# The order in which one DMA queue transposes the probabilities of an attention kernel

### What does this kernel compute?

```python
h = _layernorm(x) * (1 + ca) + sa            # x: 1 x 2048 x 512
q, k, v = (einsum('bpm,hmd->bphd', h, W) + b for W, b in ...)   # 16 heads of 128
logits = einsum('bqhd,bkhd->bhqk', q, k) / sqrt(128)            # causal mask
attn = einsum('bhqk,bkhd->bqhd', softmax(logits), v)
x = x + ga * (einsum('bqhd,hdm->bqm', attn, O_w) + O_b)
h = _layernorm(x) * (1 + cb) + sb
x = x + gb * moe(h)      # 64 routed experts, 4 per token, and 2 shared ones
```

### Which lines change?

In `turn_probs(h, j, 0)`, the first two row tiles, all `p_hi` transposes of the groups are issued and then all of `p_lo`. In `turn_probs(h, j, 1)`, the last two, the order is hi 0, hi 1, lo 0, lo 1, and from group 2 on hi and lo of a group. After the change the last two row tiles go group by group: hi 0, lo 0, hi 1, lo 1, and so on. For block 3, the `p_lo` transpose of the first two row tiles of group 3 (the last group) is no longer issued with those of the other groups, but right ahead of the two last transposes of group 3. The number of transposes, their sizes, and every consumer's wait stay as they are.

```diff
-            def turn_probs(h, j, r):
-                wait_alone(p_hi, h * NT + (TB * j + 2 * r + 2))
+            def turn_first_rows(h, j):
+
+                wait_alone(p_hi, h * NT + (TB * j + 2))
                 for g in range(j + 1):
-                    if r == 0:
-                        n = groups_before(j) + g
-                        wait_alone(pv_group, slot_free(n, h))
-                    turn_pair(h, j, r, g, 0)
-                    if r == 1 and g == min(1, j):
+                    wait_alone(pv_group, slot_free(groups_before(j) + g, h))
+                    turn_pair(h, j, 0, g, 0)
+                wait_alone(p_lo, h * NT + (TB * j + 2))
+                for g in range(min(j + 1, QB - 1)):
+                    turn_pair(h, j, 0, g, 1)
+
+            def turn_last_rows(h, j):
+                wait_alone(p_hi, h * NT + (TB * j + 4))
+                for g in range(j + 1):
+                    if g == QB - 1:
+                        turn_pair(h, j, 0, g, 1)
+                    turn_pair(h, j, 1, g, 0)
+                    if g == 0:
                         wait_alone(p_lo, h * NT + (TB * j + 4))
-                        for gg in range(g + 1):
-                            turn_pair(h, j, r, gg, 1)
-                    if r == 1 and g > 1:
-                        turn_pair(h, j, r, g, 1)
-                if r == 0:
-                    wait_alone(p_lo, h * NT + (TB * j + 2))
-                    for g in range(j + 1):
-                        turn_pair(h, j, r, g, 1)
+                    turn_pair(h, j, 1, g, 1)
```

More of the change, by code:

```diff
@@ L508, in stage @@
             def stage(h, j, prev, nxt):
-                turn_probs(h, j, 0)
-                turn_probs(h, j, 1)
+                turn_first_rows(h, j)
+                turn_last_rows(h, j)
                 if j == 0:
@@ L531, in _ @@
                 load_wo(hd)
-            turn_probs(H - 1, 1, 0)
+            turn_first_rows(H - 1, 1)
             for hd in range(3, 6):
                 load_wo(hd)
-            turn_probs(H - 1, 1, 1)
+            turn_last_rows(H - 1, 1)
             store_at(H - 1, 0)
@@ L539, in _ @@
                 load_wo(hd)
-            turn_probs(H - 1, 2, 0)
+            turn_first_rows(H - 1, 2)
             for hd in range(9, 12):
                 load_wo(hd)
-            turn_probs(H - 1, 2, 1)
+            turn_last_rows(H - 1, 2)
             store_at(H - 1, 1)
```

### What did one profiled run look like?

How to read it: one execution, slowest core, us unless ns; L and a number is a source line. 1 busy time by engine, 2 the same in 40 slices (tenths; PEclk the granted TensorE clock), 3 DMA queues, 4 the chain that set the end, 5 groups by cost and what they waited for, 6 DMA issues and landing times.

```text
span 2159.0 us, 33337 instructions
## 1 busy us (share of the span) xinstructions
PE 2045.3 (95%) x10121; PEld 1522.3 (71%) x10121; DVE 1384.6 (64%) x3219; ACT 1105.9 (51%) x1638; POOL 387.2 (18%) x411
## 2 busy tenths in 40 slices
PE   6899999999999999999999999999999989999997
PEld 3667677676676676766766766767887768777775
DVE  7677686686685866866867768655644843333365
ACT  3566565575575755755756657542424134444310
POOL 5211010110110100101101101434000122222264
PEclk9999999999999999999999999999999999999998
DMA  6488787787878877878788878895532069999664
GB/s 210 93 152 164 149 160 153 151 160 159 161 153 161 160 152 151 159 154 161 151 165 154 161 152 160 174 209 183 156 98 65 1 201 306 311 304 317 197 200 154
DMA packets 932174, 366.08 MB, mean 170 GB/s; under 512 B 754800, under 2 KB 885920, under 8 KB 932128
## 3 DMA queue, kind: packets, MB, share of 16 engines
q1 hardware_dynamic: 921888, 331.93, 68.2%
q0 software_dynamic: 10240, 33.56, 5.0%
HBM read 138.86 MB, written 41.94 MB: 84 GB/s over the span
## 4 chain that ended last, share of the span: by engine, by line
PE 72%; SPq 10%; DMA 7%; POOL 4%; DVE 4%; issue 3%; ACT 1%; POOLq 0%; DVEq 0%; ACTq 0%
PE gen L1549 9%; PE gen L1551 9%; PE gen L1550 9%; SPq L476 9%; PE strip L1549 7%; PE strip L1551 6%; PE strip L1550 6%; PE pv L1549 6%; PE pv L1550 5%; PE pv L1551 5%; PE strip L1845 4%; DMA pT<-p_lo 2%; DMA wd_sb<-in_L_ffn_Wd 2%; PE strip L1852 2%; POOL gath L814 2%
## 5 line engine op out<-in xcount | busy, mean ns | idle before, releaser
L1161 DVE SCALAR_TENSOR_TENSOR p_lo<-exps,rinv,p_hi 128x512 f16<-128x512 f32 (+3 forms) x256 | 397.3, 1568 | 35.1 <-ACT p_hi L867 32.8
L858 ACT ACTIVATE exps<-exps,nbias 128x128 f32<-128x128 f32 (+15 forms) x256 | 306.2, 1197 | 132.2 <-DVE nbias L1147 130.8
L1144 DVE TENSOR_SCALAR_CACHE_REDUCE exps<-strip 128x512 f32<-128x512 f32 (+3 forms) x640 | 359.6, 606 | 2.7 <-PE strip L1604 2.0
L867 ACT ACTIVATE p_hi<-exps,rinv 128x512 f16<-128x512 f32 (+3 forms) x256 | 336.7, 1351 | 31.5 <-DMA pT<-p_lo 27.0
L1549 PE MATMUL pv<-pT,v 128*128 128x512 f16 (+3 forms) x640 | 230.5, 360 | 37.1 <-DMA pT<-p_lo 37.1
L1549 PE MATMUL strip<-kT_hi,qT_hi 128*128 128x512 f32 (+3 forms) x640 | 248.4, 388 | 12.2 <-DVEq L1238 6.2
L1551 PE MATMUL strip<-kT_hi,qT_lo 128*128 128x512 f32 (+3 forms) x640 | 234.5, 366 | 0.0
L1550 PE MATMUL strip<-kT_lo,qT_hi 128*128 128x512 f32 (+3 forms) x640 | 234.0, 366 | 0.0
L1550 PE MATMUL pv<-pT,v 128*128 128x512 f16 (+3 forms) x640 | 230.0, 359 | 0.0
L713 POOL TENSOR_TENSOR wq_lo<-wq_raw,wq_hi 128x512 fp32r<-128x512 f32 x16 | 20.8, 1298 | 1151.8 <-ACT wq_hi L837 1151.8
L1551 PE MATMUL pv<-pT,v 128*128 128x512 f16 (+3 forms) x640 | 225.5, 357 | 0.0
(11 more groups left out here) (240 smaller groups left out, 4453.7 us busy)
## 6 DMA issues: line engine op xcount, KB each, us to landing
at_dram<-at_f SPq DMA_DIRECT2D x64, 256.0 KB, 2.6
wg_sb<-in_L_ffn_Wg SPq DMA_DIRECT2D x64, 256.0 KB, 5.2
wu_sb<-in_L_ffn_Wu SPq DMA_DIRECT2D x64, 256.0 KB, 5.5
wd_sb<-in_L_ffn_Wd SPq DMA_DIRECT2D x64, 256.0 KB, 6.1
yb_dram<-yb SPq DMA_DIRECT2D x64, 256.0 KB, 6.0
a_f<-at_dram SPq DMA_DIRECT2D x58, 256.0 KB, 2.8
pT<-p_hi SPq DMA_TRANSPOSE x320, 3.3
pT<-p_lo SPq DMA_TRANSPOSE x320, 3.3
```

The source lines that it names most:

```text
L858: nc.scalar.activation(row, row, ACT.Exp, bias=nbias[:, t:t + 1], accum_out=rsum[:, t:t + 1]).then_inc(row_probs, 1)
L867: nc.scalar.activation(p_hi16[:, 0:j + 1, t, :], row, ACT.Copy, scale=rinv[:, t:t + 1]).then_inc(p_hi, 1)
L1144: nc.vector.tensor_scalar(exps[:, t, 512 * ch:512 * ch + w], strip[u % STRIPS][:, 0:w], SCALE, None, ALU.mult, ALU.max, accum_out=cmax[:, ...
L1161: nc.vector.scalar_tensor_tensor(p_lo16[:, 0:j + 1, t, :], row, rinv[:, t:t + 1], p_hi16[:, 0:j + 1, t, :], ALU.mult, ALU.subtract).then_i ...
```

### How long did it take before?

| what | value |
|---|---|
| time, median of 3 runs | 2162.06 us (2158.59 to 2163.74) |
| profiled execution | 2160.82 us |
| its span | 2159.0 us |
| TensorE (PE) busy | 2045.3 us, 95% |
| VectorE (DVE) busy | 1384.6 us, 64% |
| ScalarE (ACT) busy | 1105.9 us, 51% |
| transposes into `pT` | 320 of `p_hi`, 320 of `p_lo` |
| one of them, from issue to landing, median | 3.3 us |
| chain that ended last: PE | 72% |
| chain that ended last: SyncE's queue (SPq) | 10%, of it line 476 (the transposes) 9% |

### Faster or slower?

New time over old: 0.9854, so faster.

The changed kernel takes 2128.62 us (median of 4 runs, 2127.13 to 2134.49) against 2161.53 us for the kernel before (4 runs): a ratio of 0.9854 with a 95% interval of 0.9831 to 0.9876, or 33 us less. The forecast was 2120 us, in a range of 2104 to 2140.

A forecast was written before the change was run, and what follows sets the result against it. Attention was taken as bound by TensorE, which waits for transposes once per head. Per head 2.34 + 1.4 − 0.6 = 3.1 us, 47 us for 15, kept at 42, gave 2120 us, range 2104 to 2140.

The forecast's parts named there:

- the wait was the queue's, not the softmax's: Block 3's first sum, at a change of heads: its 2.34 us wait for p_lo's last transpose is SyncE's queue, not the softmax.
- taking two transposes out from ahead of lo 0 removes that wait: Block 3's first sum: lo 0, issued near 743.5, lands near 746.8, before TensorE is free at 747.3; the 2.34 us go.
- The clock: Matmuls after the wait: some seven, spaced at 0.43 instead of 0.22 us, return to full rate without idle time, saving 1.4 us.
- The wait that comes back at the last group: Group 3 of block 3: last transpose lands near 756.2, TensorE wants the group at 755.6, so 0.6 us of wait returns.
- The strongest way to slower: Blocks 1 and 2: one more transpose behind the p_lo wait, 1.3 us each; net 0.9 us a head, about 2175 us; slower 0.03.
- The cut: Whole attention: the gain of 47 us for 15 heads lowered to 42, since other waits will take up some.

### Why was the prediction right, and which terms were mis-sized?

**The main cause.** At each of the 15 changes of heads TensorE waited for the first group's transposes, 37.1 us in all, and in 12 of them it then ran at half its clock for some 3 us. Issuing the first group's transposes earlier, in a queue that issues as many as before, halved the waiting (19.1 us) and kept the clock at all changes of heads but the first. The whole change took the attention from 1364.6 to 1331.4 us. Of these 33.2 us, 17.9 are the clock's: in the old order, with the wait merely filled by ten matmuls that are then overwritten, the attention took 1346.7 us. The rest, 15.3 us, is the wait that became shorter, 18.0 us less, of which two things took some back: short stops ahead of groups 1 and 2 (1.9 us over the 15, by the starts of the matmuls) and the half clock at the first change of heads. The kernel before shows the same split without an experiment: from the scores' last matmul to the next projection it takes 13.4 to 13.9 us where the clock falls, 12.0 and 12.1 us at the two changes in mid-run where it stays (494.16 and 1091.62), and 10.9 to 11.0 us after the change, everywhere but at the first change of heads. That is about 1.6 us for the clock and 1.1 us for the wait.

**That the wait was the queue's, not the softmax's: right for the last row tiles, but not the whole of it.** The forecast read from the trace that both halves of the last rows' probabilities were finished about 5 us before their transposes were issued (at 738.7 and 741.5, for transposes at 743.59 and 746.33). After the change the same engines do the same work, and at the change of heads that the forecast read (the sum of block 3 starts at 749.67 us before the change, at 730.27 us after it) the wait ahead of the first matmul of the sum has gone from 2.34 us to zero. What the forecast did not look at is when the queue starts on the block. The kernel before at that change of heads, in the timeline, and then what the queue itself waited for from 731 to 757 us (what for, us in total, times, longest):

```profile
727.18 3.88 ACT L867 ACTIVATE p_hi<-exps,rinv 128x2048 f16<-128x2048 f32 x2
...
731.29 6.59 SPq L476 DMA_TRANSPOSE pT<-p_hi  x4
```

```profile
SPq L439 <- ACT p_hi L867: 3.7, 1, 3.7
SPq L439 <- PE pv L1551: 1.1, 2, 0.9
```

ScalarE ended the first row tiles' `p_hi` at 731.06, and the queue, idle until then, began at 731.29; among its first four transposes it waited 1.1 us more for free slots. After the change these waits are 3.6 and 1.1 us. So the time at which the queue ends a block hangs on the softmax of the first row tiles too; no run here moved that.

**That taking two transposes out from ahead of lo 0 removes that wait: right, but one was enough for the whole gain.** With only the last row tiles put group by group, the first wait was 0.94 us and the kernel took 2129.91 us. With only the `p_lo` transpose of group 3 issued late, and the old order otherwise, it was 0.95 us and 2124.45 us. With both, no wait at that place, 2128.62 us. The sum cannot end before the last transpose of the block has landed, and in each order the queue issues the same number at the same pace. At that change of heads TensorE starts group 3 at 739.56 with the whole change, 0.05 us after that landing; with either half alone at 739.17 and 738.95, 0.09 and 0.05 us after it; before, it was 2.7 us after it (759.03 and 756.33). So what the first group gains beyond one transpose, the later groups pay. From the scores' last matmul to the next projection it there takes 13.54 us before (747.09 to 760.63), 10.97 us with the whole change, 11.02 us with the group order alone and 11.08 us with the late transpose alone (12.04 us with the wait filled in the old order).

**The clock: right in size, but not at every head.** The forecast had 1.4 us for seven matmuls at half rate, in each of 15 changes of heads. The half rate was granted in 12: at the change of heads that the forecast read, the granted clock was 0.50 for 3.2 us, 8 matmuls, before the change and 1.00 after it. The filled wait puts the price at 17.9 / 12 = 1.5 us each. In the kernel before, from a sum that keeps the clock to the next head's it takes 83.9 to 84.1 us, from one that loses it 85.3 to 85.9 us. The Trainium skill, "TensorE: Matmul & The Clock Gate", "What's actually happening", says that a monitor of the engine's activity gates its clock; the traces agree as far as that: with the wait filled by matmuls the granted clock stayed at 1.00 at all 15 changes of heads, with the engine idle it fell at 12.

**The wait that comes back at the last group: too small.** This is the term that was most off: 0.6 us a head were forecast, and 19.1 / 15 = 1.3 us were measured, 1.08 at the change of heads that it read. The forecast set the last landing at 8.9 us after TensorE is free and TensorE's own arrival at group 3 at 8.3 us. Measured were 9.29 us (730.27 to 739.56) and 8.2 us (to 738.48, which is 739.56 − 1.08). The transposes went out 1.37 us apart rather than 1.35 (eight steps from 725.32 to 736.29). TensorE was free 0.3 us sooner against the queue: 4.95 us after the first of the block's last nine transposes went out (725.32 to 730.27), against 5.26 us in the kernel before (742.07 to 747.33). And it took 0.22 us per matmul rather than 0.23. A short stop ahead of group 2, 0.27 us more than the usual distance at that change of heads, was not forecast.

**The sum.** Forecast: 2.34 + 1.4 − 0.6 = 3.1 us a head, 47 in all, cut to 42 for waits not foreseen. At the same change of heads, measured: 13.54 − 10.97 = 2.57 us; over the attention 33.2 us, 2.2 us a change. The 47 us were 14 too many. The wait at the last group accounts for 10 (19.1 us against 0.6 × 15 = 9), the clock for 3 (17.9 against 21), the short stops and the half clock at the first change for about 3; the wait at the first group made up 2 (37.1 us against 2.34 × 15 = 35). The cut was a guess; it covered 5 of the 14.

**The strongest way to slower: it did not come.** One more transpose behind the wait for `p_lo` in blocks 1 and 2 was to cost 1.3 us each. With the old order in these blocks and the change in block 3 alone the attention took 1331.9 us, with the new order everywhere 1331.4 us: no cost, and no gain either. All waits of TensorE for transposes lie at the changes of heads, in every trace.

### What carries over to other kernels?

Where a queue issues many transfers back to back for a consumer that works through them in groups, put the transfers in the order in which the groups are consumed. Stop once the consumer arrives at the last group no later than its data: from there on another order cannot help, only fewer, faster or earlier transfers could, and none of these three was tried here. Here either half of the change alone shortened the attention by about 33 us (33.5 and 32.7), and both together by no more (33.2). Look also at what starts the queue: here its first transpose of a block waited for the softmax. Price a wait of TensorE with the clock behind it: waits of 2.3 to 2.8 us cost 1.5 us more in 12 cases of 15, and with the wait left where it was, matmuls put into it to no other end won 18 us of attention time. The Trainium skill, "DMA: Bandwidth & Descriptors", "Silent corruption: two transposing streams in flight at once", warns that transposes from two queues in flight together can spoil each other's data, so a second queue is no simple way out of this limit; no run here tried one.

### What was not expected of the hardware?

The length of a wait did not decide alone whether the clock fell. In the kernel before it stayed at 1.00 after a wait of 2.81 us (at 153.26) and of 2.41 us (at 494.16), and fell after 2.34 and 2.44 us (at 749.67 and 578.18). With the group order alone it stayed at 1.00 after 0.94 us, and with the late transpose alone after 2.28 us (at 149.75). In the changed kernel it fell at the first change of heads, where the wait ahead of group 3 was 1.97 us: it was 0.69 from 157.4 to 159.9 and 0.56 from there to 162.0. What tells these cases apart was not found.

The transposes fill the DMA engines, not only the queue that issues them: while the queue issues little else than these transposes, the stretches show a DMA share of 1.00 to 1.05 at 186 to 191 GB/s. One transpose moves 128 × 1024 × 2 bytes = 262 KB, and 262 KB every 1.37 us is 191 GB/s, the same number within the spread. By that a queue that only issued faster would hardly have ended sooner; it was not tried.
